# The seam between an FFN loop and an attention loop reordered, with filler matmuls in waits of TensorE

**Profiler page.** The page is one execution under the profiler, slowest core; times in us unless marked ns, Lnnn a source line. Parts: engine busy times, 40 slices in busy tenths (PEclk is TensorE's granted clock), DMA queues, the critical chain, the costliest instruction groups (busy, mean ns, idle before and its releaser), DMA issues.

```text
span 1289.5 us, 21901 instructions
## 1 busy us (share of the span) xinstructions
PE 1191.6 (92%) x7114; PEld 943.3 (73%) x7114; DVE 919.0 (71%) x1826; ACT 761.9 (59%) x1768; POOL 618.7 (48%) x612
## 2 busy tenths in 40 slices
PE   4899999999689999678899999999999999999996
PEld 3788888888534444356788888888888888888884
DVE  5678888877479998666766766676676666766762
ACT  3787777775378889654655545454554445545541
POOL 4224788887588775232333434433334344333331
PEclk9999999999899999888999999999999999999998
DMA  6465345433386764503010110010101100101000
GB/s 196 162 229 180 125 147 188 150 122 90 99 180 174 218 173 123 147 25 123 30 37 22 32 39 20 24 37 28 45 12 33 45 20 24 37 28 37 1 17 16
DMA packets 117991, 110.72 MB, mean 86 GB/s; under 512 B 67488, under 2 KB 82336, under 8 KB 117664
## 3 DMA queue, kind: packets, MB, share of 16 engines
q1 hardware_dynamic: 117920, 109.82, 28.9%
HBM read 71.00 MB, written 24.12 MB: 74 GB/s over the span
## 4 chain that ended last, share of the span: by engine, by line
PE 47%; DVE 11%; ACT 7%; issue 5%; SPq 2%; DMA 1%; POOL 1%; DVEq 0%; ACTq 0%
PE bank L2115 37%; PE bank L2160 3%; ACT pr L2030 2%; PE bank L2141 2%; ACT f_h L1429 2%; PE bank L1505 2%; PE bank L1494 1%; PE bank L1498 1%; DVE s_nmax L1772 1%; DVE f_h L1205 1%; SPq L1125 1%; DVE a_xln L1741 1%; DVE a_xo L1799 1%; DVE qT_lo L1765 1%; DVE f_hmax L1211 1%
## 5 line engine op out<-in xcount | busy, mean ns | idle before, releaser
L2030 ACT ACTIVATE pr<-bank,s_nbias,q_scale 128x256 f32<-128x256 f32 x256 | 141.2, 561 | 150.3 <-DVE s_nbias L1778 150.2
L1940 POOL TENSOR_TENSOR pr<-pr,p_rden 128x512 f32<-128x512 f32 x64 | 99.0, 1547 | 193.5 <-DVE p_rden L1782 193.5
L1929 POOL TENSOR_TENSOR q_sq<-q_raw 128x512 f32<-128x512 f32 x64 | 67.8, 1060 | 162.0 <-ACT q_raw L2018 162.0
L1790 DVE TENSOR_TENSOR pT_lo<-bank,pT_hi 128x512 fp32r<-128x512 f32 x128 | 82.5, 686 | 53.8 <-ACT pT_hi L2039 53.7
L440 DVE SCALAR_TENSOR_TENSOR D<-bank,D 128x384 f32<-128x384 f32 x128 | 70.2, 553 | 61.8 <-PE bank L963 53.5
L2115 PE MATMUL bank<-wo_hi,oT_hi 128*128 128x512 f32 x256 | 105.8, 413 | 8.8 <-DVE wo_lo L1726 6.8
L2115 PE MATMUL bank<-wq_hi,a_xT_hi 128*128 128x512 f32 x256 | 106.7, 417 | 5.7 <-DVE a_xT_lo L1745 5.7
L1936 POOL TENSOR_TENSOR q_scale<-q_me,neg_half 128x4 f32<-128x4 f32 x64 | 65.0, 1015 | 79.9 <-DVE q_me L1761 79.9
L2115 PE MATMUL bank<-wo_lo,oT_hi 128*128 128x512 f32 x256 | 102.6, 401 | 0.0
L2115 PE MATMUL bank<-pool_r,a_xT_hi 128*128 128x512 f32 x256 | 102.3, 400 | 0.0
L2115 PE MATMUL bank<-wq_hi,a_xT_lo 128*128 128x512 f32 x256 | 102.0, 398 | 0.0
(11 more groups left out here) (291 smaller groups left out, 3708.3 us busy)
## 6 DMA issues: line engine op xcount, KB each, us to landing
w_stage<-in_L_ffn_w SPq DMA_DIRECT2D x48, 512.0 KB, 4.0
w_int_scratch<-w_stage_int SPq DMA_DIRECT2D x24, 256.0 KB, 2.3
x_res<-in_x SPq DMA_DIRECT2D x8, 512.0 KB, 6.2
ctx_in<-in_ctx SPq DMA_DIRECT2D x8, 512.0 KB, 5.7
kT_scratch<-kT_out SPq DMA_DIRECT2D x8, 512.0 KB, 3.5
v_scratch<-v_out SPq DMA_DIRECT2D x8, 512.0 KB, 4.6
planes<-in_L_ffn_pweight SPq DMA_DIRECT2D x16, 256.0 KB, 3.2
planes<-in_L_ffn_nweight SPq DMA_DIRECT2D x16, 256.0 KB, 3.6
```

The source lines that it names most:

```text
L1790: dve.tensor_tensor(pT_lo[:, j, :], psP[j][:], pT_hi[:, j, :].bitcast(F32), ALU.subtract).then_inc(s["p_lo"], 1)
L1929: pool.tensor_tensor(q_sq[:], q_raw[:], q_raw[:], ALU.mult).then_inc(s["q_sq"], 1)
L1940: pool.tensor_tensor(pr[:, GH // 2:], pr[:, GH // 2:], rden[:, GH // 2:].unsqueeze(2).to_broadcast([P, GH // 2, S]), ALU.mult).then_inc(s[ ...
L2030: last = act.activation(pr[:, h, :], psS[h // 2][:, (h % 2) * S:(h % 2 + 1) * S], ACT.Exp, bias=nbias[:, h:h + 1], scale=q_scale[:, p, h:h ...
```

**Timings so far.**

| | us |
|---|---|
| median of three runs | 1290.65 |
| profiled execution, its own time / its span | 1291.26 / 1289.5 |
| TensorE busy, 7114 matmuls | 1191.6 (92%) |
| VectorE / ScalarE / GpSimd busy | 919.0 / 761.9 / 618.7 |
| last up-projection of the FFN ends | 529.3 |
| first query projection (12 matmuls) starts | 545.43 |
| transposes of unit 0's probabilities start | 568.42 |
| output projection of unit 0 with attend of unit 1, then the same of units 1 and 2, start | 582.63, 595.18, 609.26 |
| the same of unit 4 with attend of unit 5 starts | 636.46 |
| attend of the last unit ends | 1269.87 |

**Computes.**

```python
x = x + tanh(g_xattn[0]) * mlstm(LN(x), ctx, ctx, ...)            # 16 heads of 32, over ctx (8, 256, 512)
x = x + tanh(g_ffn[0])   * bitlinear_ffn(LN(x), w1, w2, w3)       # the FFN: 512 -> 2 x 2048 -> 512
x = x + tanh(g_xattn[1]) * attention(LN(x), ctx, Wq, Wk, Wv, Wo)  # 16 query heads of 128, 4 KV heads
x = x + tanh(g_ffn[1])   * (LN(x) @ plane_weight.T + bias)        # weight = sum of 4 sigmoid planes, 512 x 512

def bitlinear(x, w):            # rmsnorm, activations rounded to 8 bits, weights to -1, 0, 1
def attention(h, ctx, ...):     # q = rms_norm(h @ Wq), k = rms_norm(ctx @ Wk), v = ctx @ Wv
    scores = einsum("bqhd,bkhd->bhqk", q, k) / sqrt(128)
    return einsum("bhqk,bkhd->bqhd", softmax(scores), v).reshape(B, S, 2048) @ Wo
```

**Modification.** The last two row blocks of the FFN are written out in the attention's part of each engine. The first tile is normalised from `core.x` in SBUF instead of a copy from HBM, inside these blocks, and its transposes stand in the last one. The splitting of the weights and of the first keys is set between the FFN's last steps, and the FFN's last down-projection moves behind the scores of unit 0. A one-column `Exp` stands ahead of the last `h_round` on ScalarE. In the first four units the split of the output weights (`w_high`, `w_low`) moves from the end of the unit to a place behind `p_high` and `p_low`. In all units VectorE does `residual` ahead of `normalise`, and `normalised` behind `q_low` and `k_low`. Keys and values have semaphores of their own. TensorE gets 13 bf16 matmuls without a use ahead of `down(n - 1)`, and 7, 13 and 6 fp32r ones in the last three steps. Tensors get other places in SBUF so that these overlaps are free of conflicts.

```diff
+FFN_PAD = 64
...
+        def store_planes():
             sp.wait_ge(s["plane_sum"], NT)
             sp.dma_start(core.wsum_d, wsum[:]).then_inc(s["plane_out"], 16)
+
+        def stored():
             turn_n(NT - 1)
             sp.wait_ge(s["stored"], 16 * NT)
             sp.wait_ge(s["plane_out"], 16)
             sp.wait_ge(s["bias_out"], 16)
 
-        return last_row_block
+        for n in range(NT - 1):
+            row_block(n)
+        return row_block, store_planes, stored
...
-        for n in range(NT):
+        for n in range(NT - 2):
...
-        for n in range(NT + 1):
+        for n in range(NT - 2):
             row_block(n)
+        return h_norm, sum_planes
...
-        for n in range(NT + 1):
+        for n in range(NT - 1):
             row_block(n)
+        return square, silu, h_round, plane_tanh
...
-        for n in range(NT):
+        for n in range(NT - 1):
             if n == 2:
                 pe.wait_ge(s["w_down"], 16 * NSL)
-            body(n, n % 2, n - 2 if n >= 2 else None, n + 1 if n + 1 < NT else None)
-        down(NT - 2)
-        return down
-
-    return s, sync_part, vector_part, gpsimd_part, scalar_part, tensor_part
+            body(n, n % 2, n - 2 if n >= 2 else None, n + 1)
+        return up, down
+
+    def keep_busy(pe, count):
+
+        pe.wait_ge(s["h"], NSL * NT - 1)
+        for i in range(count):
+            pe.matmul(psB[2][:], core.ident_bf[:], w3T[:, i % FC, :], start=True, stop=True)
...
+    wq_rest, wq_lo = sb("wq_rest", [P, NKV - 1, EC, GD], F32R), wq_place(core.pool32_r)
...
+    warm = sb("exp_warm", [P, 1])
...
+    first_xT = core.bank[7]
...
+    def x_rows(n, p):
+
+        if isinstance(n, int) and n < TPB:
+            return core.x[:, n, :]
+        return x_in[:, p, :]
+
+    def xT_bank(n):
+
+        return first_xT if isinstance(n, int) and n == 0 else psT
...
-    def sync_part(sp, last_row_block):
+    def sync_part(sp, row_block, store_planes, stored):
         def load_x(n, p):
 
-            if not (isinstance(n, int) and n < 2):
+            if not (isinstance(n, int) and n < 2 * TPB):
...
-        sp.wait_ge(f["b_mm"], NSL * NT)
-        sp.wait_ge(f["stored"], 16 * (NT - 2))
-        load_x(0, 0)
         load_kv_first()
-        load_x(1, 1)
-        last_row_block()
+        row_block(NT - 1)
+        store_planes()
+        row_block(NT)
+        stored()
...
+            if first and k < NKV:
+                if k == 0:
+                    dve.wait_ge(f["bias_out"], 16)
+                w_low(NKV + k)
             if first:
                 for c in W_TURNS.get(k, ()):
                     last_low(c)
+            if m is not None and k % NKV == 0:
+                residual(m, p)
...
-            m4 = ahead(b, k, NKV, last)
-            if k % NKV == 0 and m4:
-                normalised(tile_of(*m4), m4[1] // NKV)
-            if not (first and k == 0) and k % NKV == 0:
-                residual(tile_of(b, k) - 1, 1 if k == 0 else 0)
             o_low(u)
             if n2:
                 q_low(u + 2)
                 if n2[1] < NKV:
-                    kv_low(*n2)
-            if first and k < NKV:
-                if k == 0:
-                    dve.wait_ge(f["plane_out"], 16)
-                    dve.wait_ge(f["bias_out"], 16)
-                w_low(NKV + k)
-            m5 = ahead(b, k, NKV + 1, last)
+                    k_low(*n2)
+            m4, m5 = ahead(b, k, NKV, last), ahead(b, k, NKV + 1, last)
+            if k % NKV == 0 and m4:
+                normalised(tile_of(*m4), m4[1] // NKV)
+            if n2 and n2[1] < NKV:
+                v_low(*n2)
...
         product, h_maximum, h_sums, h_scale, h_cast, ffn_residual = ffn
-        product(NT - 1, 3)
-        h_maximum(NT - 1, 1)
-        h_sums(NT - 1, 1)
+        n = NT - 2
+        product(n - 1, 3)
+        h_maximum(n - 1, 1)
+        h_sums(n - 1, 1)
+        product(n, 0)
         norm(0, 0)
-        h_scale(NT - 1, 1)
+        product(n, 1)
+        h_scale(n - 1, 1)
+        h_maximum(n, 0)
+        product(n, 2)
         normalised(0, 0)
-        h_cast(NT - 1, 1)
-        ffn_residual(NT - 2, 0)
+        h_cast(n - 1, 1)
+        ffn_residual(n - 2, 0)
+
+        n = NT - 1
+        product(n - 1, 3)
+        h_maximum(n - 1, 1)
+        h_sums(n - 1, 0)
+        product(n, 0)
+        product(n, 1)
+        h_scale(n - 1, 0)
+        h_maximum(n, 0)
+        product(n, 2)
+        x_low(0)
+        norm(1, 1)
+        h_cast(n - 1, 0)
+        ffn_residual(n - 2, 1)
+
+        product(n, 3)
+        h_maximum(n, 1)
+        h_sums(n, 1)
         w_low(0)
-        x_low(0)
+        h_scale(n, 1)
+        k_low(0, 0)
+        k_low(0, 1)
         w_low(1)
-        dve.wait_ge(f["hT1"], 16 * NT // 2)
-        kv_low(0, 0)
+        h_cast(n, 1)
+        ffn_residual(n - 1, 0)
+        q_low(0)
+        dve.wait_ge(f["plane_out"], 16)
+        q_stats(0, 0)
         w_low(2)
-        q_stats(0, 0)
-        ffn_residual(NT - 1, 1)
-        q_low(0)
+        row_max(0, 0)
         w_low(3)
-        q_stats(1, 1)
-        row_max(0, 0)
         normalise(0)
         q_low(1)
-        kv_low(0, 1)
-        norm(1, 1)
+        ffn_residual(n, 1)
+        v_low(0, 0)
+        q_stats(1, 1)
+        v_low(0, 1)
...
+        h_norm(NT - 3)
         norm(0)
+        sum_planes(NT - 2, 0)
+        h_norm(NT - 2)
+        sum_planes(NT - 1, 1)
+        norm(1)
+        h_norm(NT - 1)
         q_square(0)
         q_power(0, 0)
         q_square(1)
         scale_probs(0)
         q_power(1, 1)
         q_square(2)
-        norm(1)
...
+            if first and k < NKV:
+                if k == 0:
+                    act.wait_ge(f["stored"], 16 * NT)
+                w_high(NKV + k)
...
-            if first and k < NKV:
-                if k == 0:
-                    act.wait_ge(f["stored"], 16 * NT)
-                w_high(NKV + k)
...
+        n = NT - 1
+        square(n - 1, 3)
+        silu(n, 0)
+        silu(n, 1)
+        square(n, 0)
+        x_high(0)
+        square(n, 1)
+        silu(n, 2)
+        for q in range(NSL):
+            h_round(n - 1, 0, q)
+        square(n, 2)
+        plane_tanh(n)
+        silu(n, 3)
+        square(n, 3)
         act.wait_ge(f["staged"], 16 * (NKV + 2))
         act.wait_ge(f["b_mm"], NSL * NT)
         w_high(0)
-        x_high(0)
+        act.wait_ge(f["hq"], NT - 1)
+        k_high(0, 0)
+        k_high(0, 1)
         w_high(1)
-        act.wait_ge(f["hT1"], 16 * NT // 2)
-        kv_high(0, 0)
-        w_high(2)
+        act.activation(warm[:], core.gate[:, 0:1], ACT.Exp)
+        for q in range(NSL):
+            h_round(n, 1, q)
+        act.wait_ge(f["plane_sum"], NT)
         q_copy(0)
         q_high(0)
+        w_high(2)
+        q_copy(1)
         w_high(3)
-        q_copy(1)
-        act.wait_ge(f["plane_out"], 16)
+        q_high(1)
+        act.wait_ge(f["hT1"], 16 * NT // 2)
         exps(0, 0)
-        q_high(1)
-        kv_high(0, 1)
+        v_high(0, 0)
         q_copy(2)
+        v_high(0, 1)
         for k in range(U):
...
+            if isinstance(u, int) and u == 0:
+                pe.wait_ge(f["res"], NT)
...
+        n = NT - 1
+        up(n, 1, 0)
+        up(n, 1, 1)
+        pe.wait_ge(f["x_ev"], NT)
+        x_turn(0, 0)
+        up(n, 1, 2)
+        down(n - 2)
+        up(n, 1, 3)
+        keep_busy(pe, 13)
+        down(n - 1)
         pe.wait_ge(f["sil"], NSL * NT)
         pe.wait_ge(f["h"], NSL * NT)
-        x_turn(0, 0)
         q_project(0, 0, 0)
-        down(NT - 1)
         q_turn(0, 1)
         q_project(1, 0, 1)
         scores(0, 0, 0)
         q_turn(1, 1)
+        down(n)
         q_project(2, 0, 2)
...
+        def keep_busy_last(count):
+
+            pe.wait_ge(s["exp"], U * B)
+            for i in range(count):
+                pe.matmul(psS[0][:], b_hi[:, 0, 0:P], b_hi[:, i % EC, :], start=True, stop=True)
+
+        keep_busy_last(7)
         out_project(U * B - 1, NT - 1, NKV - 1)
+        keep_busy_last(13)
         y_turn(NT - 1, U * B)
+        keep_busy_last(6)
         pe.wait_ge(s["b_out"], NT - 1)
         y_product(NT - 1, U * B)
```

More of the change, by code:

```diff
@@ L1076, in ffn_stage @@
     sa, sbb, s_sq = sb("f_sa", [P, 4]), sb("f_sb", [P, 4]), sb("f_s_sq", [P, 4])
+    hmax, hss = sb("f_hmax", [P, 2, 2]), sb("f_hss", [P, 2, NSL])
+    hm, hs, he, r3, rb, m3, rm3, c3 = (
+        sb("f_" + n, [P, 1]) for n in ("hm", "hs", "he", "r3", "rb", "m3", "rm3", "c3"))
+    out_s = sb("f_out_s", [P, 2])
+    sb("f_pad", [P, FFN_PAD])
     xc, y = sb("f_xc", [P, 2, E]), sb("f_y", [P, E])
@@ L1080, in ffn_stage @@
     h = sb("f_h", [P, 2, FF])
+    planes = sb("planes", [P, 2, 2, PLANE_COLS])
+    halves = sb("plane_halves", [P, PLANE_COLS // NBITS, 2])
     hq = sb("f_hq", [P, FF], BF16)
     hT = sb("f_hT", [P, 2, FC, P], BF16)
[L1083 to L1090, removed]
     wsum = sb("plane_sum", [P, EC * E])
@@ L1155, in row_block @@
                 stage_weights(n - 3)
```

(113 more changed lines are left out.)

**Forecast.** TensorE was taken to bound the kernel nearly everywhere except the seam, first units and end. Gains of 14 + 7 + 7 + 2 = 30 us gave 1260.7, put at 1262 us for new waits, range 1252 to 1274.

**After the run.** Run time went down by 3.7%.

The changed kernel takes 1243.06 us (median of four runs, 1240.19 to 1244.23) against 1290.61 us: a ratio of 0.9625 with a 95% interval of 0.9603 to 0.9648.

The account below looks back on a forecast made before the run.

Parts of the forecast that it names:

- The seam: Where FFN and attention loops meet: no copy, earlier projection, table load off the chain; unit 0's probabilities turned near 554, 14 us gained.
- first step: First query projection after the FFN: waits only for the down-projection, starts near 537 instead of 545.43, takes 2.78 us.
- The first units: Units just after the FFN: output-weight splits fall into gaps; 7 us gained of an 11 us excess.
- The loop: Attention units: `residual` and `normalised` leave the path to the scores; 7 us gained of TensorE's 6.9 and 3.7 us waits.
- A second reading: Attention loop: `normalised`, the moved layer norm scaling, takes 0.6 us off the path to the scores.
- The end: Last product of the kernel: with the clock held, 2.78 instead of 5.07 us, less filler overrun; 2 us gained.
- The other side: Attention units: `normalise` waits for `residual`, early splits delay first units; 40 us lost against 30, about 1300; slower given 0.03.
- the two middle terms: The gains forecast for the units after the seam and for the attention loop, 7 us each.

**Why the prediction was right in direction and short by 19 us.**

**Main cause.** The gain of 47.5 us comes from what stands ahead of what in the queues of VectorE and ScalarE. The kernel before with two such moves alone (the split of the output weights early in the first four units; the residual ahead of the softmax normalisation, and the layer norm's scaling behind the low parts of queries and keys) took 1260.55 us, 30.6 less than before. Undone one by one in the changed kernel, the first move costs 14.2 us (1257.27) and the second 18.0 (1261.02). Nearly all of the rest is the seam between the FFN and the attention, 14.9 us shorter by the profile. The changed kernel without any filler matmul took 1246.42 us: by the profiles the fillers gave about 1 us at the seam and 2 at the end.

**The seam was right in its sum, and late by 2.3 us in its first step.** The forecast followed the chain through the new order: first query projection near 537, behind nothing but a down-projection, and the probabilities of unit 0 turned near 554. They came at 539.35 and 554.88. The 2.3 us of the first were lost where TensorE waited until 536.09 for the DMA transpose of the rounded hidden rows; its cast on VectorE came at 530.10 instead of 527.18, and the low part and the statistics of the attention's first tiles, 1.2 us, now stand right ahead of it. Only 0.9 us of them were left at unit 0's probabilities, since ScalarE was busy with the last rounding to 542.01 in any case. The table load of 1.28 us did leave the chain: it now runs from 537.59 to 538.87, ahead of the last rounding, and no load stands ahead of the first exponentials. The Trainium skill, "ScalarE: Activation LUTs", section "What ACT_TABLE_LOAD costs", gives about 1283 ns for the load alone, the same for every set of functions; the trace agrees with 1.28 us.

**The first units were mis-sized: 7 us forecast, 15.1 measured.** The mechanism was right: the split of the output weights, 1.92 us on ScalarE and 2.30 us on VectorE, falls into gaps. Put back at the end of the unit it makes these units 12.8 us longer. The step that failed is the size, "about 13 us against 10.8 later; of the excess of 11 us I count 7". Five units took 68.0 us, 13.6 each, so the excess over 10.8 was 14.0 us and not 11. And 7 of 11 was a discount with no row behind it: all of the excess went and 1.1 us more, as these units now take 52.9 us, 10.6 each. TensorE's idle time in them fell from 11.4 to 2.2 us. The other 6.0 us are its busy time, 56.7 against 50.7, which the forecast did not price: the mean granted clock of the stretch was 0.93 and is 1.00 now. Eighteen matmuls right behind a wait for the split took 5.96 us in a stretch at 0.66, and take 4.14 now.

**The loop was mis-sized: 7 us forecast, 16.6 measured.** The mechanism was right again, as both operations put back cost 18.0 us. The step that failed took the two rows of TensorE's waits, 10.6 us for 700 to 1270 us, for all there was to win, and counted 7 of it. The idle time from unit 5 to unit 62 was 14.7 us and fell to 3.1; another 5.1 us stood inside the matmuls' busy time, which fell from 610.8 to 605.7 us for the same 3369 matmuls. With the two moves alone in the kernel before it was 605.8, so this too comes from the order. The Trainium skill, "Perfetto Trace Analysis", section "Identifying the Most-Contended Engine", calls the matmuls' busy share a poor measure of how near a kernel is to its limit. By that rule the trace agrees: TensorE was busy 97.7% of this stretch (610.8 of 625.4 us), and the stretch still became 2.7% shorter.

A second reading was off, though the sum did not use it: the moved layer norm scaling was priced at 0.6 us. At its old place it took 1.27 us in 15 of 16 tiles, beside GpSimd's scaling of the probabilities; at its new one it takes 0.54 in 15 of 16. With the residual's 0.66 us VectorE's queue ahead of the low parts is 1.9 us shorter per tile, not 1.3. The delay also pushed the low part of the keys beside GpSimd's next operation, where it took 0.8 us and more instead of 0.42. Put back alone, the residual costs 8.9 us and the layer norm scaling 12.1.

The Trainium skill, "SBUF — State Buffer", section "SBUF: two separate sides", says that VectorE and GpSimd share one pair of ports under an exclusive lock: when VectorE's instruction uses both of its ports, or has two inputs in SBUF against a GpSimd instruction that reads SBUF, the one that starts second is blocked until the first has ended. The trace agrees: the scaling takes 1265 ns where it meets a GpSimd instruction, and ends 0.28 us after it both beside the probabilities' scaling (821.60 after 821.32) and beside the squares of the query (566.13 after 565.85). It takes 539 ns where it meets none. The low part of the heads' output, with one input in PSUM, keeps its 0.69 us beside the same GpSimd instruction (602.03 in the changed kernel).

**The end was right.** 2 us forecast, 2.0 measured: the last product takes 3.02 us instead of 5.07, with the granted clock at 1.00 to the end instead of 0.53. Without fillers it is at 0.54 again, and the end takes 27.3 instead of 25.7 us.

**The other side did not come.** The fear was that the normalisation of the probabilities would wait for the residual, and so for the output projection, and that the early weight splits would delay the first units, at 2 us in each of 16 plus 4 units. The first units became 15.1 us shorter. VectorE waits about 0.5 us for that projection (6.6 us in 13 tiles), but after the residual it still waits 1.3 us for the exponentials (812.57 the residual, 814.60 the reciprocal): the wait lies in a gap.

**The range.** It ended at 1252, too high, because the two middle terms were discounted and nothing in the rows asked for it: with their measured 15.1 and 16.6 us the sum would have been 14 + 15.1 + 16.6 + 2 = 47.7 us, against 47.5 measured. That this comes so close is partly luck: the seam's mark moved by 13.5 us and not 14, and no term stood for the stretch ahead of it.

What stays open: the seam's 14.9 us were not taken apart further (by the runs, the kernel with the two moves alone and the changed kernel without fillers differ by 14.1 us); which share is the missing copy from HBM, the early low part or the new place of the down-projection was not tried.

**What to carry to other kernels.**

When one engine bounds a pipelined loop, look at the queue of the engine that feeds it: an operation that nobody waits for soon belongs behind the ones that release the bound engine, or in a gap where its engine waits anyway. Price a moved operation by its duration at the place it leaves, not by its shortest, and look whether the place it leaves or the one it gets lies beside an operation of GpSimd. Take a stretch's excess from its start and end marks and not from a rounded length of a unit, and do not discount it unless a row shows what would take the freed time back. Do not take TensorE's idle time for all that its waits cost: in this loop it was 11.6 of the 16.6 us won, as the matmuls behind a wait took longer too. Filler matmuls gave about 2 us in the waits at the very end, where the last product ran at the low clock without them, and about 1 us at the seam, where dense work followed and the clock came back by itself.

**What the runs showed of the hardware that was not expected.**

- A 128x512 f32 TENSOR_SCALAR of VectorE out of SBUF took 1265 ns when it was issued beside a TENSOR_TENSOR of GpSimd over SBUF, and 539 ns otherwise, nearly without spread in 13 to 14 instructions each. Beside GpSimd's squares of the query a 128x256 TENSOR_TENSOR of VectorE with both inputs in SBUF, the low part of keys or values, took 0.8 to 1.26 us, and 0.42 us otherwise.
- Without fillers the granted clock was 0.66 from 535 to 540 us, where TensorE's wait of 5.1 us ended, and 1.00 in the next 5 us, with TensorE busy for 4.92 us of it. In the kernel before, with TensorE idle from 540 to 545, it was 0.56 and then 0.50 up to 550.
- The 18 matmuls of output projection and attend take 4.18 us in most units of the two kernels that have the query and output weights at their old places, and 4.14 us in the five with the new ones and in the changed kernel. Over 58 units that is some 2 us; which tensor's place does it was not tried. With the loop's order alone, though, the old places gave 609.0 us for the loop, against 608.8 and 607.4 with the new ones, so the effect is no larger than the scatter of two profiles.
